# Products for q and k in a fused attention and graph layer kernel: three fp32r products of split operands, or one plain fp32 product

**Profile.** The page is one execution under the profiler, slowest core; times in us unless marked ns, Lnnn a source line. Parts: engine busy times, 40 slices in busy tenths (PEclk is TensorE's granted clock), DMA queues, the critical chain, the costliest instruction groups (busy, mean ns, idle before and its releaser), DMA issues.

```text
span 548.2 us, 10199 instructions
## 1 busy us (share of the span) xinstructions
PE 503.9 (92%) x3245; PEld 391.7 (71%) x3260; DVE 424.0 (77%) x1011; ACT 408.2 (74%) x816; POOL 125.1 (23%) x173
## 2 busy tenths in 40 slices
PE   5899999999999999998999999989999989999881
PEld 3456777766767766645788968888678987779781
DVE  3887778787888788844777779977799766998675
ACT  4568788888888887677766687678876788867874
POOL 5723333333333332221000020300111200204004
PEclk9999999999999999999899999999999989999895
DMA  5411111111111111101000000000100001000012
GB/s 144 168 40 40 57 42 56 44 56 57 57 57 57 59 40 38 39 21 39 1 0 1 2 1 1 1 1 1 77 0 0 0 0 78 0 0 0 0 77 78
DMA packets 10833, 19.63 MB, mean 36 GB/s; under 512 B 1584, under 2 KB 2480, under 8 KB 10800
## 3 DMA queue, kind: packets, MB, share of 16 engines
q1 hardware_dynamic: 8496, 15.03, 8.2%
q10 hardware_dynamic: 2304, 4.20, 2.0%
HBM read 10.83 MB, written 4.19 MB: 27 GB/s over the span
## 4 chain that ended last, share of the span: by engine, by line
PE 62%; ACT 15%; DVE 15%; issue 6%; ACTq 1%; POOL 1%; DMA 1%; DVEq 0%; SPq 0%; POOLq 0%
PE psum L938 12%; PE psum L271 9%; PE psum L940 8%; ACT k_or_gates L845 7%; PE psum L244 4%; PE psum L297 4%; PE psum L256 4%; ACT out_sb L1035 3%; PE psum L372 3%; PE psum L310 3%; PE psum L323 3%; DVE fc L866 2%; PE psum L334 2%; DVE cell L869 2%; PE psum L346 2%
## 5 line engine op out<-in xcount | busy, mean ns | idle before, releaser
L845 ACT ACTIVATE k_or_gates<-psum,b_lstm 128x256 f32<-128x256 f32 (+2 forms) x312 | 151.7, 560 | 22.8 <-PE psum L940 14.0
L938 PE MATMUL psum<-h_split,w_hi 128*128 128x256 f32 (+2 forms) x576 | 143.3, 315 | 13.5 <-ACT k_or_gates L845 11.3
L938 PEld LDWEIGHTS psum<-h_split,w_hi 128*128 128x128 f32 x576 | 102.2, 195 | 20.0 <-ACT k_or_gates L845 13.0
L940 PE MATMUL psum<-h_step_split,w_hi 128*128 128x256 f32 (+2 forms) x384 | 93.6, 315 | 3.7 <-DVE h_step_split L896 3.4
L938 PE MATMUL psum<-h_split,w_lo 128*128 128x256 f32 (+2 forms) x288 | 88.5, 312 | 0.0
L852 ACT ACTIVATE tanh_c<-cell 128x512 f32<-128x512 f32 (+2 forms) x88 | 45.2, 513 | 47.8 <-DVE cell L869 33.2
L940 PEld LDWEIGHTS psum<-h_step_split,w_hi 128*128 128x128 f32 x384 | 65.7, 189 | 9.1 <-DVE h_step_split L896 4.6
L271 PE MATMUL psum<-k_or_gates,q_sb 128*128 128x512 f32 x128 | 65.4, 592 | 0.8
L448 ACT ACTIVATE pr<-sc 128x512 f32<-128x512 f32 x64 | 40.5, 632 | 25.6 <-DVE sc L592 25.6
L940 PE MATMUL psum<-h_step_split,w_lo 128*128 128x256 f32 (+2 forms) x192 | 58.5, 311 | 0.0
L938 PEld LDWEIGHTS psum<-h_split,w_lo 128*128 128x128 f32 x288 | 56.5, 196 | 1.3
(11 more groups left out here) (92 smaller groups left out, 907.3 us busy)
## 6 DMA issues: line engine op xcount, KB each, us to landing
xt<-x_cols SPq DMA_DIRECT2D x16, 256.0 KB, 2.9
xr<-x_rows SPq DMA_DIRECT2D x16, 256.0 KB, 2.8
x_rows<-x ACTq DMA_DIRECT2D x16, 256.0 KB, 2.3
out<-out_sb SPq DMA_DIRECT2D x6, 512.0 KB, 2.6
out<-out_sb SPq DMA_DIRECT2D x4, 256.0 KB, 2.1
w_raw<-w_ih SPq DMA_DIRECT2D x3, 256.0 KB, 3.4
w_raw<-w_hh SPq DMA_DIRECT2D x3, 256.0 KB, 3.8
w_in<-w_ih SPq DMA_DIRECT2D x1, 256.0 KB, 4.4
```

Source lines behind the costliest of these rows:

```text
L845: nc.scalar.activation(gates[c][:, gate, 0:n], psum[:, BANK[c][gate], 0:n], ACT.Tanh if gate == GATE_G else ACT.Sigmoid, bias=b_lstm[:, p ...
L938: return nc.tensor.matmul(shaped(bank, slot)[:, batches], weights, h_view(h_split[c][:, x_part], slot)[:, batches], **flags)
L940: return nc.tensor.matmul(bank, weights, h_step_split[c][:, x_part, 0:n], **flags)
```

**Old kernel.**

| what | value |
|---|---|
| time, median of 3 runs (lowest, highest) | 547.97 us (547.52, 548.23) |
| time of the profiled execution, and its span | 550.03 us, 548.2 us |
| mean granted clock of TensorE, as a share of full speed | 0.979 |
| busy, share of the span: TensorE, VectorE, ScalarE, GpSimd | 92%, 77%, 74%, 23% |
| GpSimd, L750 and L754 (high and low parts of x) | 13 each, 1271 and 1276 ns each |

**Task.**

```python
qkv = h @ W                                   # h is x, W is 128 x 384
q, k, v = ...                                 # 4 heads of 32
scores = einsum('bhid,bhjd->bhij', q, k) / sqrt(32) + mask
out = einsum('bhij,bhjd->bhid', softmax(scores), v)
x1 = layernorm(x + out)
h = relu(adj @ (x1 @ Wg0 + bg0))
h = relu(adj @ (h @ Wg1 + bg1))
for p in 1..4:  # the last state of an LSTM over each window of p nodes replaces the row at its end
    h[:, idx_p, :] = lstm_last(Wih[p-1], Whh[p-1], bih[p-1], bhh[p-1], windows(h, p))
y = layernorm(x1 + h)
```

**Change tried.** q and k become plain fp32 products in all 16 iterations. The high and low parts of x and of the weights of q and k, the instructions of GpSimd and VectorE that make them, their buffers, and the waits on them are removed.

```diff
@@ -96,8 +96,6 @@
             sc = s1("sc", [D, 2, GW])
             pr = s1("pr", [D, 2, GB, GW])
             pt = s1("pt", [D, 2, GW])
-            x_parts = s1("x_parts", [D, 2, GW], F32R)
-            wqk_parts = s1("wqk_parts", [D, 2, 2 * D], F32R)
 
             xr = s1("xr", [D, 2, GW])
             wq = s1("wq", [D, 3 * D])
@@ -147,7 +145,6 @@
             ones_ready = sem("ones_ready")
             degree_mm = sem("degree_mm")
             w_hi_done, w_split = sem("w_hi_done"), sem("w_split")
-            x_hi_done, x_split, wqk_hi_done, wqk_split = sem("x_hi_done"), sem("x_split"), sem("wqk_hi_done"), sem("wqk_split")
             q_mm, k_mm, v_mm = sem("q_mm"), sem("k_mm"), sem("v_mm")
             q_ready, k_ready, v_ready = sem("q_ready"), sem("k_ready"), sem("v_ready")
             score_mm, max_ready, shifted, exp_ready = sem("score_mm"), sem("max_ready"), sem("shifted"), sem("exp_ready")
@@ -172,12 +169,6 @@
 
                 return isinstance(it, int) and it == groups + 1
 
-            FIRST_SPLIT = 3
-
-            def in_parts(it):
-
-                return not isinstance(it, int) or it >= FIRST_SPLIT
-
             def norms(it):
 
                 return holds(it, 3) and not (isinstance(it, int) and it == groups + 2)
@@ -290,13 +281,7 @@
                 def projection(it, j, which):
 
                     at = slice(which * D, (which + 1) * D)
-                    if not in_parts(it):
-                        return nc.tensor.matmul(psum[:, which, :], wq[:, at], xt[:, j % 2, :], start=True, stop=True)
-
-                    for m, (w_part, x_part) in enumerate(((0, 0), (1, 0), (0, 1))):
-                        mm = nc.tensor.matmul(psum[:, which, :], wqk_parts[:, w_part, at], x_parts[:, x_part, :],
-                                              start=(m == 0), stop=(m == 2))
-                    return mm
+                    return nc.tensor.matmul(psum[:, which, :], wq[:, at], xt[:, j % 2, :], start=True, stop=True)
 
                 def first_layer_y(it, j):
 
@@ -360,10 +345,6 @@
                         pe.wait_ge(xt_in[j % 2], slot_dmas(it, j, 0) + 16)
 
                         need(pe, *((y1_ready, it - 3) if holds(it, 4) else (q_ready, it)))
-                        if isinstance(it, int) and it == FIRST_SPLIT:
-                            pe.wait_ge(wqk_split, 1)
-                        if in_parts(it):
-                            pe.wait_ge(x_split, it - (FIRST_SPLIT - 1))
                         projection(it, j, 0).then_inc(q_mm, 1)
                         need(pe, *((h1_added, it - 3) if holds(it, 4) else (k_ready, it)))
                         projection(it, j, 1).then_inc(k_mm, 1)
@@ -572,13 +553,6 @@
                 nc.vector.tensor_scalar(bias0[:], bg0[:], deg_col[:, 0:1], None, ALU.mult).then_inc(setup_dve, 1)
                 dve.wait_ge(degree_mm, 1)
                 nc.vector.tensor_scalar(bias1[:], psum[:, 7, 0:D], bg1[:, 0:1], None, ALU.mult).then_inc(bias1_ready, 1)
-                dve.wait_ge(setup_dve, 3)
-                dve.wait_ge(bias1_ready, 1)
-                nc.vector.tensor_copy(wqk_parts[:, 0, :], wq[:, 0:2 * D]).then_inc(wqk_hi_done, 1)
-                dve.wait_ge(wqk_hi_done, 1)
-                nc.vector.tensor_tensor(wqk_parts[:, 1, :], wq[:, 0:2 * D], wqk_parts[:, 0, :].bitcast(F32),
-                                        ALU.subtract).then_inc(wqk_split, 1)
-
                 def max_of(it, j, b):
                     n = (it - 1) * GB + b
                     dve.wait_ge(score_mm, n + 1)
@@ -742,23 +716,9 @@
                     pool.wait_ge(rstd_ready, g3 + 1)
                     nc.gpsimd.tensor_tensor(nmr[:, s3, :], neg_mean[:], rstd[:, s3, :], ALU.mult).then_inc(shift_ready, 1)
 
-                def split_x(it, j):
-
-                    g = it + 1
-                    pool.wait_ge(xt_in[(j + 1) % 2], slot_dmas(it, j, -1) + 16)
-                    pool.wait_ge(k_mm, g)
-                    nc.gpsimd.tensor_tensor(x_parts[:, 0, :].rearrange("p (b t) -> p b t", b=GB),
-                                            xt[:, (j + 1) % 2, :].rearrange("p (b t) -> p b t", b=GB),
-                                            ones[:].unsqueeze(1).to_broadcast([D, GB, D]), ALU.mult).then_inc(x_hi_done, 1)
-                    pool.wait_ge(x_hi_done, g - (FIRST_SPLIT - 1))
-                    nc.gpsimd.tensor_tensor(x_parts[:, 1, :], xt[:, (j + 1) % 2, :], x_parts[:, 0, :].bitcast(F32),
-                                            ALU.subtract).then_inc(x_split, 1)
-
                 def body(it, j):
                     if norms(it):
                         norm(it, j)
-                    if not isinstance(it, int) or FIRST_SPLIT <= it + 1 < groups:
-                        split_x(it, j)
                     if last_with_pv(it):
                         norm(it + 1, j + 1)
 
```

**Predicted.** The prediction took TensorE to bound the steady first stage and summed 547.97 + 2.9 (plain products in 13 iterations) - 1.6 (start) = 549.2 us, with a range of 547.7 to 550.8 us.

**Effect.** The edit cost 0.69% of the run time.

The kernel after the change takes 552.36 us in the median (551.41 to 553.27), against 548.10 us for the kernel before, timed beside it (547.52 to 548.37). The ratio of the executions is 1.0069, with a 95% interval of 1.0047 to 1.0091; the quotient of the two medians, 1.0078, lies in it. The change makes the kernel slower, and the time lies above the range that was forecast (547.7 to 550.8 us). The profiled execution after took 553.27 us, its span is 550.7 us.

The account below looks back on a forecast made before the run.

Parts of the forecast that it names:

- later stages: The stages after the first: they keep their code and should keep their time.
- The loop's term: First stage, iterations 3 to 15: plain fp32 q and k take 1.72 against 1.50 us, 0.22 us more each, + 2.9 us.
- the gain at the start: Start: without VectorE's weight split, TensorE's 1.58 us idle before its second v product goes, - 1.6 us.
- What bounds the loop: Steady first stage: TensorE is the limit, busy 13.95 of 14.00 us; removing GpSimd's split saves nothing there.
- The way to a time that is not slower: Loop: the extra 0.22 us falls into slack hidden by TensorE's modelled busy ends in every iteration, leaving 546.4 us.

**Why the prediction was wrong.**

It forecast 549.2 us (547.7 to 550.8), from a loss of 2.9 us in the loop, a gain of 1.6 us at the start and later stages that keep their time. The measured time is 552.36 us, 3.2 us more. The loop's term was 1.4 us too small and the gain at the start about 0.8 us too large; of the rest the last paragraph of this part tells.

**The main cause.** The kernel became slower because the plain fp32 products of q and k hold TensorE longer than the three fp32r products each that they replace, and TensorE sets the period of the first stage, the time from q of one group to q of the next. With the products alone made plain, and both splits left running, the kernel took 553.0 us and its period was 14.65 us, as with the whole change; before, the period was 14.32 us. Over the thirteen iterations, from q of group 3 to the first product of the LSTM, the profile after shows 231.62 us against 227.37 before, 4.25 us more.

**What bounds the loop: right.** The prediction took TensorE as the limit and said that removing GpSimd's split of x saves nothing. With GpSimd's split of x alone taken out of the loop the kernel took 547.54 us (ratio 0.9991, 0.9973 to 1.0009) and the period stayed at 14.32 us.

**The size of the loss in the loop: wrong, 0.22 instead of 0.32 us per iteration.** This is the first step that failed. The prediction priced plain fp32 by iteration 2, in which the kernel before uses plain products too, at 1.72 us from the start of q to the start of v, and set it against 1.50 us for the split products in iteration 9. Those two rows do not begin alike. In iteration 2 of the kernel before, the weight load of q stands in the timeline well ahead of q's first pass, behind a long product of the scores:

```profile
19.04 0.19 PEld L294 LDWEIGHTS psum<-xt,wq 128*128 128x128 f32 x1 [0.24 <-issue]
...
19.47 1.02 PE L294 MATMUL psum<-xt,wq 128*128 128x512 f32 x2
```

From iteration 3 on, q follows short products of the probabilities with v, and its first weight load begins only when q itself does. Short windows of the timeline show each pass (one matmul record; a plain product has two) by its start. The split products in iteration 9 of the kernel before, the weight loads first:

```profile
117.25 1.23 PEld L297 LDWEIGHTS psum<-x_parts,wqk_parts 128*128 128x128 f32 x6 [0.20 <-issue]
...
117.25 0.50 PE L297 MATMUL psum<-x_parts,wqk_parts 128*128 128x512 f32 x1
...
117.59 0.63 PE L297 MATMUL psum<-x_parts,wqk_parts 128*128 128x512 f32 x2
...
117.82 0.62 PE L297 MATMUL psum<-x_parts,wqk_parts 128*128 128x512 f32 x2
...
118.05 0.85 PE L297 MATMUL psum<-x_parts,wqk_parts 128*128 128x512 f32 x3
...
118.28 0.62 PE L297 MATMUL psum<-x_parts,wqk_parts 128*128 128x512 f32 x2
...
118.51 0.39 PE L297 MATMUL psum<-x_parts,wqk_parts 128*128 128x512 f32 x1
118.75 0.27 PE L372 MATMUL psum<-wq,xt 128*128 128x128 f32 x1
```

And the plain products in iteration 9 of the kernel after:

```profile
117.21 0.30 PEld L284 LDWEIGHTS psum<-xt,wq 128*128 128x128 f32 x2 [0.20 <-issue]
...
117.21 0.70 PE L284 MATMUL psum<-xt,wq 128*128 128x512 f32 x1
...
117.75 1.02 PE L284 MATMUL psum<-xt,wq 128*128 128x512 f32 x2
...
118.17 0.59 PE L284 MATMUL psum<-xt,wq 128*128 128x512 f32 x1
...
118.60 0.59 PE L284 MATMUL psum<-xt,wq 128*128 128x512 f32 x1
119.03 0.38 PE L353 MATMUL psum<-wq,xt 128*128 128x128 f32 x2
```

From start to start a split pass takes 0.23 us, and the first one 0.34: 0.11 us of its weight load lies open, as that load starts with the pass. A plain pass takes 0.43 us, and the first one 0.54, with the same 0.11 us open. So like for like it is 1.50 against 1.82 us. The prediction held a place with the load hidden against a place with the load open, and lost 0.11 x 13 = 1.4 us by it. The trace before had what the right reading needs: six starts at a distance of 0.23 us give 1.39 us, four at 0.43 give 1.71, a difference of 0.32 us. The Trainium skill, "FP8 and Floating Point Precision", section "TensorE Precision Notes", gives true fp32 four passes through the array (not the records called passes above). One bf16 product of 512 columns (the mask's) takes 0.21 to 0.23 us here from its start to the next product's, so four times that distance is an estimate of 0.84 to 0.92 us for one plain product; the two records of 0.43 us measured make 0.86 us, which agrees.

**The gain at the start: a wait that only some executions have.** The prediction booked 1.58 us, TensorE's wait for the first copy of v, which in turn waits for VectorE's split of the weights; it read this from one execution. Against that execution the profile after gains even 2.01 us (q of group 3 at 29.99 instead of 32.00 us). But with the split kept and the products plain, q of group 3 started at 30.00 us, as early as without the split; with the kernel before unchanged it started at 32.10 us in another execution. The split costs the start where VectorE's subtraction runs beside GpSimd's subtraction of the LSTM's weights (1.44 and 1.45 us instead of 0.43 us), and that hangs on how soon TensorE's first products are done: the product behind the first v product starts at 8.34 to 8.80 us in the three profiles where the subtraction took 0.43 us, and at 9.40 and 9.79 us in the two of the unchanged kernel. Six profiles of kernels that split the weights on VectorE put q of group 3 0.8 us later than 30.00 us on average (an estimate: two at 32.00 and 32.10, one at 30.75, three at 29.86 to 30.00). In the medians, moving the split to GpSimd alone gave 546.85 against 547.83 us, and putting it back into the kernel after gave 552.94 against 552.36 us: 0.6 to 1.0 us, and neither clear of the spread. So a term of 1.6 us was booked where about 0.8 stands.

**The way to a time that is not slower: it did not come.** The prediction allowed that slack hidden behind modelled ends might take up the extra TensorE time. All three kernels with plain products in every iteration (the change, the change with VectorE's split kept, and the kernel before with the products alone made plain) have the period 14.65 us; none of it was absorbed.

**The later stages: taken to keep their time; what stays open.** 548.1 us with 4.2 more and 0.8 less make 551.5 us, and 552.36 was measured. The interval of the ratio, 1.0047 to 1.0091, is 2.6 to 5.0 us and holds the sum of these two, 3.4 us, so the times alone do not ask for a third cause. The profiles do show a place for one. The second stage, whose code is the same, took 288.8 to 289.1 us in the three profiles with plain products and 287.2 to 288.8 in the five others. From the LSTM's first product to the fifth tanh of its cells behind it, on ScalarE, it is 16.72 to 16.78 us in the three and 15.45 to 15.56 us in the five others, 1.2 to 1.3 us more. Whether every execution with plain products loses this is not known from three profiles. Here are both ends in the kernel after, and then in the second profile of the kernel before:

```profile
261.61 0.36 PE L898 MATMUL psum<-h_split,w_hi 128*128 128x256 f32 x1 [0.80 <-ACT k_or_gates L805]
...
278.35 0.63 ACT L812 ACTIVATE tanh_c<-cell 128x512 f32<-128x512 f32 x1 [0.93 <-DVE cell L829]
```

```profile
259.50 0.36 PE L938 MATMUL psum<-h_split,w_hi 128*128 128x256 f32 x1 [0.81 <-ACT k_or_gates L845]
...
275.06 0.63 ACT L852 ACTIVATE tanh_c<-cell 128x512 f32<-128x512 f32 x1 [0.93 <-DVE cell L869]
```

In this stretch the granted clock falls in all three, to 0.50 to 0.52 and then 0.63 to 0.65; here the rows of the kernel after, where the figure with the clock is the third from the end:

```profile
264.00:268.00 4.00, 3.13 (x14) 3.13 (x15) 3.19 (x6) 3.15 (x6) 0.00 (x0) 0.52 0.00 0
268.00:272.00 4.00, 4.00 (x20) 3.81 (x19) 3.14 (x6) 2.66 (x6) 0.00 (x0) 0.63 0.02 4
```

The same stretches of the kernel before, in its second profile:

```profile
264.00:268.00 4.00, 4.00 (x23) 3.96 (x23) 2.54 (x6) 3.12 (x6) 0.00 (x0) 0.66 0.02 4
268.00:272.00 4.00, 4.00 (x19) 3.29 (x18) 3.20 (x6) 2.54 (x5) 0.00 (x0) 1.00 0.00 0
```

In the first profile of the kernel before it is 0.81 and 0.76 from 260 to 268 us. The three other profiles, whose LSTM begins earlier, at 253.65 to 258.84 us, show no fall from its start to 272 us. So in these eight profiles the fall goes with a late start of the LSTM (261.47 to 261.61 us with the plain products); that the late start causes it was not tested. Each profile has further falls at other places, and the time of one kernel differs by up to 4.5 us between executions (546.08 to 550.62 us for the kernel before); how much of that the falls make was not taken apart.

**What to carry to other kernels.**

When one form of an operation is priced by another place in the same trace, take the distance between single passes, not the distance from the group's start to the next group: the first pass carries the part of its weight load that the product ahead of it does not hide, 0.11 us here. On an engine that is never idle, count its passes: six of 0.23 us are less than four of 0.43, so work on engines with time to spare that makes cheaper passes possible can pay for itself, as GpSimd's split does here. And a wait that stands in one profile by a collision of two engines is a gain only in the share of executions that have the collision; ask what set the two on the same moment.

**What the runs showed of the hardware.**

A subtraction of VectorE with two operands in SBUF (128x256, fp32) took 0.43 us alone and 1.45 us beside a GpSimd subtraction that itself kept its time (1.26 against 1.27 us). TensorE's first products differ in speed between executions of like code: the eight passes of the first v product took 1.91 us in both profiles of the kernel before and 1.30 us with the weights' split kept in the kernel after, while the granted clock of the profile stands at 1.00 in all three, so in the first ten microseconds the durations have to be read and not the clock. In the LSTM the clock is seen in the durations: where it stood at 0.52 in the kernel after, products of 256 columns followed one another at 0.21 us (265.25 to 265.46), and where it stood at 1.00, with the weights' split moved to GpSimd, at 0.12 us (261.21 to 261.33).
